# A gated mixture of experts on one core: wider inner tiles, and a mix of the outputs sample by sample

### What is the reference?

```python
def _L0_cond2_ref(hidden_states, type_label, Wi0, Wi1, Wo, sWi0, sWi1, sWo, g0, g1):
    # 32 samples of 64 tokens here, width 256, inner width 1024, 5 experts
    def _gated_ffn(x, wi0, wi1, wo):
        g = jax.nn.gelu(x @ wi0, approximate=True)
        l = x @ wi1
        return g * l @ wo
    share_out = _gated_ffn(hidden_states, sWi0, sWi1, sWo)
    wi0 = Wi0[type_label]
    wi1 = Wi1[type_label]
    wo = Wo[type_label]
    hg = jax.nn.gelu(jnp.einsum('bsd,bdf->bsf', hidden_states, wi0), approximate=True)
    hl = jnp.einsum('bsd,bdf->bsf', hidden_states, wi1)
    expert_out = jnp.einsum('bsf,bfd->bsd', hg * hl, wo)
    gate_in = jnp.concatenate([expert_out[:, 0], share_out[:, 0]], axis=-1)
    weights = jax.nn.softmax(jax.nn.relu(gate_in @ g0) @ g1, axis=-1)
    return expert_out * weights[:, 0][:, None, None] + share_out * weights[:, 1][:, None, None]

# the block behind it begins with
logits = x @ router_weight.T + router_bias
```

### What does the change do?

`gated_ffn` takes inner tiles two at a time: `ge`, `hf`, `hh` and `hl` are 512 columns wide, their operations are half as many, `down` follows `up` by two double tiles, and the pieces of the next weights, the scatter of the results and the two remainders on VectorE are spread over four steps of a unit and not eight. In `mix`, ScalarE weighs the expert outputs of samples 0 to 15 one by one and GpSimd those of 16 to 31 in four pieces, both in place; VectorE weighs the shared output and adds in one operation per sample; TensorE starts on 256 tokens when their four samples are mixed. The bias table's addition, transpose and copy are placed behind the first products of the gate.

```diff
-        ge = [sb(f"ge{k}", [P, SW]) for k in range(2)]
-        LAG = 3
-        hf = [sb(f"hf{k}", [P, SW]) for k in range(2)]
-        hh = [sb(f"hh{k}", [P, SW], F32R) for k in range(LAG)]
-        hl = [sb(f"hl{k}", [P, SW], F32R) for k in range(LAG)]
+        LAG = 2
+        FS = FT // 2
+        ge = [sb(f"ge{k}", [P, 2 * SW]) for k in range(2)]
+        hf = [sb(f"hf{k}", [P, 2 * SW]) for k in range(2)]
+        hh = [sb(f"hh{k}", [P, 2 * SW], F32R) for k in range(LAG)]
+        hl = [sb(f"hl{k}", [P, 2 * SW], F32R) for k in range(LAG)]
...
-        HI_AT = (0, 1, 3, 4, 6, 7)
+        HI_AT = ((0, 1), (2,), (3,), (4, 5))
...
-                def up(u, f):
+                def up(u, g):
+                    m = FS * u + g
                     par, wb = u % 2, min(u, BLOCKS) % 2
-                    if f == 0:
+                    if g == 0:
                         pe.wait_ge(b_xl, u + 1)
-                    if f % (FT // 2) == 0 and u <= BLOCKS:
-                        pe.wait_ge(b_wlo01, 4 * u + (3 if f == 0 and u else 4))
-                    wait(pe, b_hf, FT * u + f - 1)
-                    for bank, n in ((f % 2, 0), (2 + f % 2, 1)):
-                        for k in range(KT):
-                            mm = mm3(pe, banks[bank][:, 0:SW], [w[wb][n][:, k, f * P:(f + 1) * P] for w in (wh, wl)],
-                                     [x[par][:, k, :] for x in (xh, xl)], k == 0, k == KT - 1)
+                    if g % (FS // 2) == 0 and u <= BLOCKS:
+                        pe.wait_ge(b_wlo01, 4 * u + (3 if g == 0 and u else 4))
+                    wait(pe, b_hf, m - 1)
+                    for n in range(2):
+                        for j in range(2):
+                            f = 2 * g + j
+                            for k in range(KT):
+                                mm = mm3(pe, banks[2 * n + m % 2][:, j * SW:(j + 1) * SW],
+                                         [w[wb][n][:, k, f * P:(f + 1) * P] for w in (wh, wl)],
+                                         [x[par][:, k, :] for x in (xh, xl)], k == 0, k == KT - 1)
                     mm.then_inc(b_up, 1)
 
-                def down(u, f):
+                def down(u, g):
+                    m = FS * u + g
                     par, wb = u % 2, min(u, BLOCKS) % 2
-                    pe.wait_ge(b_hl, FT * u + f + 1)
-                    if f == 0:
+                    pe.wait_ge(b_hl, m + 1)
+                    if g == 0:
                         wait(pe, b_o, u - 1)
-                    if f % (FT // 2) == 0 and u <= BLOCKS:
-                        pe.wait_ge(b_wlo2, 2 * u + (1 if f == 0 else 2))
-                    for o in range(KT):
-                        mm = mm3(pe, banks[4 + 2 * par + o][:, 0:SW], [w[wb][2][:, f, o * P:(o + 1) * P] for w in (wh, wl)],
-                                 [h[(FT * u + f) % LAG][:, :] for h in (hh, hl)], f == 0, f == FT - 1)
+                    if g % (FS // 2) == 0 and u <= BLOCKS:
+                        pe.wait_ge(b_wlo2, 2 * u + (1 if g == 0 else 2))
+                    for j in range(2):
+                        f = 2 * g + j
+                        for o in range(KT):
+                            mm = mm3(pe, banks[4 + 2 * par + o][:, 0:SW], [w[wb][2][:, f, o * P:(o + 1) * P] for w in (wh, wl)],
+                                     [h[m % LAG][:, j * SW:(j + 1) * SW] for h in (hh, hl)], f == 0, f == FT - 1)
                     mm.then_inc(b_down, 1)
 
-                for m in range(FT * UNITS + LAG):
-                    if m < FT * UNITS:
-                        up(m // FT, m % FT)
+                for m in range(FS * UNITS + LAG):
+                    if m < FS * UNITS:
+                        up(m // FS, m % FS)
                     if m >= LAG:
-                        down((m - LAG) // FT, (m - LAG) % FT)
+                        down((m - LAG) // FS, (m - LAG) % FS)
...
-                    for f in range(FT):
-                        m = FT * u + f
+                    for g in range(FS):
+                        m = FS * u + g
                         act.wait_ge(b_up, m + 1)
                         wait(act, b_hf, m - 1)
-                        act.activation(ge[f % 2][:, :], banks[f % 2][:, 0:SW], ACT.Gelu_apprx_tanh).then_inc(b_ge, 1)
+                        act.activation(ge[m % 2][:, :], banks[m % 2][:, :], ACT.Gelu_apprx_tanh).then_inc(b_ge, 1)
                         if m:
                             h_hi(m - 1)
-                        if f == 1 and u < UNITS - 1:
+                        if g == 0 and u < UNITS - 1:
                             x_hi(u + 1)
-                        if f in HI_AT and u < BLOCKS:
-                            q = HI_AT.index(f)
-                            if q == 4:
-                                wait(act, b_down, FT * u)
-                            hi(u + 1, q, (u + 1) % 2)
+                        if u < BLOCKS:
+                            for q in HI_AT[g]:
+                                if q == 4:
+                                    wait(act, b_down, FS * u)
+                                hi(u + 1, q, (u + 1) % 2)
...
-                    for f in range(FT):
-                        m = FT * u + f
+                    for g in range(FS):
+                        m = FS * u + g
                         dve.wait_ge(b_ge, m + 1)
                         wait(dve, b_hl, m - 1)
-                        dve.tensor_tensor(hf[f % 2][:, :], banks[2 + f % 2][:, 0:SW], ge[f % 2][:, :],
-                                          ALU.mult).then_inc(b_hf, 1)
+                        dve.tensor_tensor(hf[m % 2][:, :], banks[2 + m % 2][:, :], ge[m % 2][:, :], ALU.mult).then_inc(b_hf, 1)
                         if m:
                             h_lo(m - 1)
-                        if u and LAG <= f < LAG + SLOTS:
-                            (scatter if u - 1 < BLOCKS else store)(u - 1, f - LAG)
-                        if f in (0, 2) and 0 < u <= BLOCKS:
-                            lo(u, 4 + f // 2, u % 2)
+                        if u and g >= LAG:
+                            for j in range(2 * (g - LAG), 2 * (g - LAG) + 2):
+                                (scatter if u - 1 < BLOCKS else store)(u - 1, j)
+                        if g < 2 and 0 < u <= BLOCKS:
+                            lo(u, 4 + g, u % 2)
...
-        M = NTB * KT
         U = PAIRS // 2
+        ON_ACT = B // 2
 
         def by(ap):
             return ap.rearrange("p (b n) -> p b n", n=S)
 
-        def part(t, m):
-            return t[:, m % KT, (m // KT) * TB:(m // KT + 1) * TB]
+        def of(t, b):
+            return t[:, :, b * S:(b + 1) * S]
...
-                pe.wait_ge(g_bias_plus, 1)
-                pe.transpose(banks[6][0:EM * 2 * JT, 0:P], gub[:, :], ident[:, :]).then_inc(g_bias_ready, 1)
                 pe.wait_ge(g_in, 48)
                 pe.wait_ge(g_step, 1)
...
-                    pe.wait_ge(g_h, KT * (u // 2) + KT)
+                    pe.wait_ge(g_h, 4 * (u + 1))
...
+                    if u == 0:
+                        pe.wait_ge(g_bias_plus, 1)
+                        pe.transpose(banks[6][0:EM * 2 * JT, 0:P], gub[:, :], ident[:, :]).then_inc(g_bias_ready, 1)
                 mm.then_inc(g_l, 1)
 
             @block.gpsimd
             def _(pool):
                 pool.wait_ge(g_step, 8)
-                for m in range(M):
-                    wait(pool, g_h, m - 1)
-                    w = bcast(z[:, 0, (m // KT) * BS:(m // KT + 1) * BS], 2, S)
-                    pool.tensor_tensor(by(ew[m % 2][:, :]), by(part(eo, m)), w, ALU.mult).then_inc(g_ew, 1)
+                for q in range(ON_ACT // BS, NTB):
+                    for k in range(KT):
+                        at = by(eo[:, k, q * TB:(q + 1) * TB])
+                        pool.tensor_tensor(at, at, bcast(z[:, 0, q * BS:(q + 1) * BS], 2, S), ALU.mult).then_inc(g_sw, 1)
...
-                act.wait_ge(g_bias_ready, 1)
-                act.activation(bt[:, :], banks[6][0:EM * 2 * JT, 0:P], ACT.Copy).then_inc(g_bias, 1)
                 act.wait_ge(g_const, 1)
                 act.activation(lowx[:, :, :, :], bcast(bcast(num[:, :], 1, PAIRS // 2), 3, 2), ACT.Copy)
                 act.activation(blkx[:, :, :, :], bcast(bcast(num[:, 0:NBK], 1, PAIRS // 2), 3, 2), ACT.Copy)
                 act.wait_ge(g_step, 5)
                 act.activation(z[:, :, :], z[:, :, :], ACT.Exp).then_inc(g_pe, 1)
+                act.wait_ge(g_step, 8)
+                for b in range(ON_ACT):
+                    act.activation(of(eo, b), of(eo, b), ACT.Copy, scale=z[:, 0, b:b + 1]).then_inc(g_ew, 1)
                 for u in range(U):
+                    if u == 1:
+                        act.wait_ge(g_bias_ready, 1)
+                        act.activation(bt[:, :], banks[6][0:EM * 2 * JT, 0:P], ACT.Copy).then_inc(g_bias, 1)
...
-                dve.wait_ge(g_gub, 16 * (1 + NTB))
-                ub = gub[:, :].rearrange("p (e q) -> p e q", e=EM)[:, :, JT:]
```

(28 more changed lines are left out.)

### What did one profiled run look like?

The page is one execution under the profiler, slowest core; times in us unless marked ns, Lnnn a source line. Parts: engine busy times, 40 slices in busy tenths (PEclk is TensorE's granted clock), DMA queues, the critical chain, the costliest instruction groups (busy, mean ns, idle before and its releaser), DMA issues. The chain is left out here.

```text
span 1568.5 us, 31647 instructions
## 1 busy us (share of the span) xinstructions
PE 1440.2 (92%) x11109; PEld 1272.3 (81%) x11109; DVE 918.9 (59%) x1796; ACT 672.1 (43%) x1393; POOL 639.7 (41%) x481
## 2 busy tenths in 40 slices
PE   5899999995999999999649999999998999899987
PEld 4788888885988889999638888888885788688776
DVE  5645445553888886433566777777766422367635
ACT  3366655555666664333223344433333211233354
POOL 3454445554777773000224555555534000122123
PEclk9999999997999999999579999999996999999978
DMA  6233344456544444000453555554326000120001
GB/s 228 68 133 127 128 141 149 149 174 246 172 162 162 162 162 150 1 1 3 167 219 92 136 136 136 134 134 104 55 31 186 0 1 1 27 72 23 2 8 48
DMA packets 105031, 165.93 MB, mean 106 GB/s; under 512 B 21017, under 2 KB 75266, under 8 KB 103726
## 3 DMA queue, kind: packets, MB, share of 16 engines
q1 hardware_dynamic: 91246, 145.00, 26.8%
q0 software_dynamic: 13632, 18.91, 7.1%
HBM read 120.52 MB, written 45.36 MB: 106 GB/s over the span
## 5 line engine op out<-in xcount | busy, mean ns | idle before, releaser
L745 PE MATMUL bank<-ring,x_hi 128*128 x284 | 120.6, 424 | 6.9 <-DVE x_lo L1527 6.9
L939 DVE TENSOR_TENSOR hl<-hf,hh 128x256 fp32r<-128x256 f32 x152 | 126.7, 833 | 0.2 <-ACT hh L908 0.2
L973 DVE TENSOR_TENSOR hf<-bank,ge 128x256 f32<-128x256 f32 x152 | 63.9, 420 | 103.6 <-ACT ge L915 102.0
L915 ACT ACTIVATE ge<-bank 128x256 f32<-128x256 f32 x152 | 58.4, 384 | 152.0 <-PE bank L747 151.8
L399 POOL TENSOR_TENSOR e_lo<-e_raw,e_hi 128x512 fp32r<-128x512 f32 x48 | 60.6, 1290 | 133.1 <-ACT e_hi L620 133.1
L746 PE MATMUL bank<-ring,x_hi 128*128 x284 | 113.1, 398 | 0.0
L747 PE MATMUL bank<-ring,x_lo 128*128 x284 | 113.0, 398 | 0.0
L1476 ACT ACTIVATE x_hi<-bank 128x256 fp32r<-128x256 f32 x71 | 27.3, 385 | 199.0 <-PE bank L1420 190.8
L745 PE MATMUL bank<-xgh,w0h 128*128 128x256 f32 x304 | 87.7, 289 | 22.0 <-DVE xgl L986 14.6
L377 POOL TENSOR_TENSOR qk<-rc,rs 128x512 f32<-128x512 f32 x64 | 81.3, 1281 | 63.2 <-DVE rs L685 61.9
L1336 POOL DMA_INDIRECT m_sums_even<-x_y,m_ids x36 | 62.5, 1737 | 79.0 <-DVE x_weight L1535 54.0
(11 more groups left out here) (394 smaller groups left out, 4538.5 us busy)
## 6 DMA issues: line engine op xcount, KB each, us to landing
ring<-m_split SPq DMA_DIRECT2D x8, 3072.0 KB, 10.8
m_split<-e_hi SPq DMA_DIRECT2D x48, 256.0 KB, 3.4
m_split<-e_lo SPq DMA_DIRECT2D x48, 256.0 KB, 3.7
w0s<-in_c_Wi SPq DMA_DIRECT2D x11, 1024.0 KB, 7.1
w1s<-in_c_Wi SPq DMA_DIRECT2D x11, 1024.0 KB, 7.1
w2s<-in_c_Wo SPq DMA_DIRECT2D x11, 1024.0 KB, 5.6
wsub<-in_c_wT SPq DMA_DIRECT2D x32, 256.0 KB, 3.4
e_raw<-in_m_guT SPq DMA_DIRECT2D x32, 256.0 KB, 4.3
```

The lines of the kernel that those rows point to most:

```text
L745: pe.matmul(out, w[0], x[0], start=start, stop=False)
L915: act.activation(ge[f % 2][:, :], banks[f % 2][:, 0:SW], ACT.Gelu_apprx_tanh).then_inc(b_ge, 1)
L939: dve.tensor_tensor(hl[m % LAG][:, :], hf[m % 2][:, :], hh[m % LAG][:, :].bitcast(F32), ALU.subtract).then_inc(b_hl, 1)
L973: dve.tensor_tensor(hf[f % 2][:, :], banks[2 + f % 2][:, 0:SW], ge[f % 2][:, :], ALU.mult).then_inc(b_hf, 1)
```

### What were the times without the change?

| | before |
|---|---|
| time, median of 3 runs | 1571.89 us (1571.66 to 1573.05) |
| the profiled execution: time, span | 1570.6 us, 1568.5 us |
| TensorE busy (matmuls) | 1440.2 us, 92% |
| VectorE, ScalarE, GpSimd busy | 918.9, 672.1, 639.7 us |
| `hl` on VectorE, 128x256, 152 times | 126.7 us, mean 833 ns, shortest 405 ns |
| `hf` on VectorE, 128x256, 152 times | 63.9 us, mean 420 ns |
| `hh`, `ge` on ScalarE, between 450 and 650 us | mean 412 and 384 ns |
| TensorE from 394 to 742 us, waiting for `hf` / for `hl` | 7.4 us / 5.0 us, 10 times each |
| TensorE before its first transpose in `mix` | 7.2 us waiting for `sT` |

### Did it help?

Change in run time: -1.4%.

The changed kernel takes 1550.07 us (median of 4 runs, 1548.86 to 1554.10), the kernel before 1572.05 us (median of 4). The ratio is 0.9864, with a 95% interval of 0.9845 to 0.9882. The profiled execution took 1548.86 us, its span is 1547.0 us.

What follows compares the result with a forecast made beforehand. TensorE was taken to set the pace in the dense mixture, falling short in expert units where VectorE is late. From 1571.9 us, 15 for the dense mixture and 5 for the mixing stage were subtracted: 1552 us, range 1544 to 1563.

Steps and rivals of the forecast that it cites:

- the loss: Expert units of the dense mixture: TensorE loses about 2.2 us per unit, 21 to 24 us in the stage.
- two thirds: Dense mixture: share of the 21 to 24 us loss taken as recovered by the change, 15 us.
- the hidden chain: Expert units: VectorE's chain is late because its SBUF operations wait for GpSimd's long ones, 833 ns on average, 0.41 us undisturbed.
- half as many operations on SBUF: Dense mixture: the change halves the number of VectorE operations that wait for GpSimd's; no separate size given.
- double the slack: Dense mixture: the chain gets two inner tiles of slack, 5.8 us of products, where it had one, 2.9 us.
- The way to the other side: Expert units: GpSimd's chain starts 2.8 us later and could lengthen every unit by about a microsecond, 1578 us; chance 0.03 slower.
- the bias table no longer standing ahead of the gate: Start of the mixing stage: the gate's first products no longer wait for the bias table, 2.8 us go.
- mixing by samples: Mixing stage: transposes could start about 2 us after the weights, not 5.3; 2 us of 3.4 counted.

### Why was the prediction right?

**The main cause.** The kernel is 22 us faster mainly because in the eleven expert units of the dense mixture TensorE stands still much less for VectorE: 15.5 of the 20.6 us gained up to the router's logits come from there (353.5 us became 338.0), and the rest from the mixing stage. With the changed dense mixture alone the kernel took 1556.72 us, beside 1571.21 before and 1550.07 with both parts.

**What TensorE had been losing.** The prediction put the loss at 21 to 24 us, blamed it on VectorE operations that wait for GpSimd's, and expected two thirds back, 15 us. With GpSimd's weight remainders cut away and nothing else changed, the dense mixture of before took 332.1 us and not 353.5: the loss is 21.3 us and all of it is GpSimd's doing. The change recovered 15.5. The mechanism and the size of the loss were worked out; the two thirds had no working behind them, and that this share came out is luck. The rows of the kernel before that show the cause are the shortest, median and longest times of VectorE's two operations, of 256 columns both:

```profile
L973 DVE TENSOR_TENSOR hf<-bank,ge x152: 405/424/426, 392.7 to 738.7; 128x256 f32<-128x256 f32 x152
```

```profile
L939 DVE TENSOR_TENSOR hl<-hf,hh x152: 405/416/2283, 395.0 to 739.6; 128x256 fp32r<-128x256 f32 x152
```

`hf` reads one input from PSUM and one from SBUF and never takes more than 426 ns; `hl` reads both from SBUF and takes up to 2283 ns, while GpSimd works on SBUF. The trace shows how the time passes: in the expert units 46 `hl` are stretched, and 45 of them end 0.28 or 0.29 us after the end of a GpSimd operation. So such an operation waits until GpSimd's running one is over. The Trainium skill, page "SBUF — State Buffer", section "Who interferes with whom", says that a VectorE instruction with two SBUF inputs contends with a GpSimd instruction that reads SBUF, and that one with at most one SBUF input, outside the two-port performance modes, doesn't. The trace agrees, with 2283 against 426 ns.

**What the prediction didn't name: VectorE's own weight work.** VectorE also makes two remainders of 1024 columns per unit (`w2l`), with both inputs in SBUF. In ten of the eleven expert units of the kernel before, the second of them meets GpSimd's, takes 3.44 us instead of 1.21, and stands directly ahead of TensorE's longest stop:

```profile
491.95 3.44 DVE L964 TENSOR_TENSOR w2l<-w2s,w2h 128x1024 fp32r<-128x1024 f32 x1
495.31 0.41 DVE L973 TENSOR_TENSOR hf<-bank,ge 128x256 f32<-128x256 f32 x1
495.65 2.28 DVE L939 TENSOR_TENSOR hl<-hf,hh 128x256 fp32r<-128x256 f32 x1
...
495.78 0.39 PE L745 MATMUL bank<-xgh,w0h 128*128 128x256 f32 x1 [0.74 <-DVE hf L973]
```

The product at 495.78 should have started at 494.88, and waits for an `hf` that was itself quick but stood behind `w2l`. Two stops for `hl`, 0.7 and 0.3 us, follow in the same unit. So a part of the loss that goes under the name of the hidden chain starts with these weight pieces, of which the change made neither fewer nor wider.

**Which part of the change gives it back.** The prediction named two, half as many operations on SBUF and double the slack, and gave neither a share. The runs show that their worths can't simply be added. On average VectorE had time to spare (45 of 52 us busy); it was late only in the part of each unit in which GpSimd's remainders run and an `hl` takes up to 2.3 us instead of 0.4. Such a backlog can be bridged by more tiles in flight: with the narrow operations of before, but four tiles of buffering in PSUM, the dense mixture took 340.3 us, 13.1 of the 15.5 us, with VectorE then busy 50.9 of 52 us. Or it is made smaller by fewer operations, and the change needs that: its own schedule with each operation split into two of 256 columns took 366.1 us, 12.6 more than before. Whether the change has anything over deeper buffers alone isn't shown. VectorE is freer with it (40.0 of 52 us busy) and a unit takes 17.5 and not 18.2 us in the traces compared, but three executions of the changed code took 338.0, 339.0 and 341.1 us for the stage, and the deep buffers' 340.3 lies among them. The medians are as close: 1557.63 us with deep buffers, 1556.72 with the changed dense mixture, both with the old mixing stage.

**One reading of the slack was wrong in detail.** The prediction gave the hidden chain 5.8 us of products where it had 2.9. That holds for `hf`, which must be done before its PSUM bank is written again, and what TensorE's stops for it cost went from 10.0 to 0.3 us (read from the starts of the products, which follow each other every 0.12 us when nothing is late). For `hl` the slack is the same in both kernels, 4.3 us: ScalarE rounds a tile only after the gelu of the next one, and TensorE's second product then follows after two more turns of 2.16 us before, and after one of 4.3 us now. The stops for `hl` still fell from 11.9 to 5.9 us; as the slack is the same, that is the work of the fewer and wider operations (with the same order but narrow operations the stops cost 34.3 us). They rise and fall with the stage: 6.7 and 8.3 us in two other executions of the same code, in which it took 339.0 and 341.1 us.

**The way to the other side didn't come.** It said that GpSimd, which starts its remainders one inner tile later, might no longer finish them in time and lengthen every unit. TensorE never waited for a weight remainder, and the kernel of before with only the weight work moved to its new places took 1569.99 us, beside 1570.85: no difference. ScalarE did get a new wait, 14.9 us for the third matrix's load (0.3 before), but no stop of TensorE comes right behind it. It isn't the work of the later places alone, with which it was 0.4 us; what makes it stays open.

**The mixing stage: right sum, wrong shares.** Forecast were 5 us, 2.8 from the bias table no longer standing ahead of the gate and 2 from mixing by samples; measured were 5.4. From before to after, the gate's weights came 4.7 us earlier, and the first transpose followed them 0.8 us sooner; 0.2 us were lost behind it, where the bias table's transpose now stands. So the order is worth 4.5 us, and mixing sample by sample on three engines 0.8 us. Two runs with the bias table ahead of the gate and equally late loads confirm the 0.8: with the new mix the stage took 35.7 us to the logits, with the old one 36.5. The two errors of the forecast are of opposite sign, and that their sum fits is luck. The order is worth more than the wait it removes, because of TensorE's clock. The granted clock in stretches of 4 us, before:

```profile
744.00:748.00 4.00, 2.10 (x11) 2.10 (x11) 1.10 (x8) 1.64 (x2) 0.00 (x0) 0.59 0.51 109
748.00:752.00 4.00, 3.51 (x16) 3.24 (x15) 0.68 (x5) 2.75 (x3) 0.00 (x0) 0.50 1.02 436
```

and after:

```profile
724.00:728.00 4.00, 2.37 (x18) 2.01 (x17) 1.12 (x4) 0.00 (x0) 0.00 (x0) 1.00 0.00 0
728.00:732.00 4.00, 3.21 (x24) 2.99 (x24) 2.10 (x14) 3.64 (x3) 0.00 (x0) 0.88 0.49 112
```

(the column before the last two is the clock; 1.00 is 2.4 GHz, 0.50 is 1.2.) While TensorE waited for the bias table its clock fell to the lower level, and the gate's 16 products took 3.48 us; started at once they still ran at the higher one and took 1.94, and the next eight 1.26 and not 1.92. With the bias table put back they took 3.48 and 1.92 us again. The prediction priced the wait and not what the wait does to the products behind it.

The steps of the sum that were mis-sized are these two. The 2.8 us for the bias table measured 4.5 to 5. The 2 us for mixing by samples measured 0.8: the forecast counted with VectorE's short operations meeting GpSimd's four products, but not that each of the first four would wait for a whole one of them. They end 0.14 us after the four GpSimd operations (4.19 us together), and the later ones take 0.34 us. So the first four samples came 4.7 us after the weights, and the whole pieces had come after 5.5. From there TensorE's 2.45 us per 256 tokens at half clock set the pace in both kernels (19.9 and 20.1 us), so later samples being ready sooner gave nothing, as forecast.

**Nothing was given back behind it.** The gain at the logits is 20.6 us and in the span 21.5. The measured time, 1550.07 us, stands 2 us from the 1552 of the forecast.

**What stays open.** A dense stage of the changed code still takes 6 us more than the 332.1 us without GpSimd's remainders, and the stops for `hl` (5.9 us) account for it. Seven of the eight come right behind a stretched `w2l` and a stretched `hl`: one of them ends at 493.71 us, with `w2l` from 487.40 (3.43 us) and `hl` from 491.36 (2.30 us) ahead of it. Taking `w2l` off VectorE wasn't tried, nor wide operations and deeper buffers together.

### What carries over to other kernels?

An engine that is busy for 87% of a stage can still hold the bottleneck up, if its work comes late in one part of each period: look at the longest durations of its operations, not only at the mean, and ask how many microseconds of the bottleneck's work lie between producer and consumer. More tiles in flight and fewer, wider operations are then cures for the same loss, so their gains can't simply be added (13.1 and 15.5 us here, of a loss of 21.3); an operation that reads one operand from PSUM wasn't delayed at all. Count every operation of that engine, also those that have nothing to do with the chain that is late. A schedule that hands tiles over in pairs without wider operations can be worse than none. Beside a short burst on TensorE, price also the clock that a wait ahead of it costs: here removing 2.8 us of waiting was worth 4.5 us.

### What did the runs show of the hardware that was not expected?

A short pause was enough to change the clock's level: after 1.6 us of idling at the change of stage and 2.6 us of waiting for the bias table, with two small products between them, the gate's products ran at the lower level (0.59 and then 0.50 granted); after the 1.6 us alone they ran at the higher one (1.00 and then 0.88 granted).

A VectorE operation with two SBUF inputs that met one of GpSimd's ended a fixed time after it. In the expert units that was 0.28 us for 256 columns (`hl`, 45 of 46 stretched ones), 0.54 to 0.55 us for 512 (29 of 29, after the change) and 1.08 us for the 1024 columns of `w2l` (10 of 10); in the mixing stage it was 0.14 us for 128. This is a little less than the operations take undisturbed (0.41, 0.68, 1.21 and 0.34 us). What an operation lost was the rest of GpSimd's running one, up to 1.9 us with 256 columns and 1.6 with 512 beside GpSimd operations of mostly 2.4 to 3.4 us, and up to 0.8 us with 128 columns beside operations of 1.05 us. What counts then is how many operations there are and how long GpSimd's are, and hardly how wide VectorE's are.
